# A two-layer graph kernel on one core: another order on every engine and in the transfer queue, and the weights loaded at once

## The chip, the cores and the metric

The kernel runs on one core of a Trainium2 chip. The metric is the device time of one execution in microseconds (us). Three executions before the change took 2714.83 to 2717.85 us, the median is 2714.95 us. Engines: PE (TensorE, matmuls), DVE (VectorE), ACT (ScalarE), POOL (GpSimd), and SP, whose queue issues the transfers (DMAs).

## The reference

128 graphs of 128 nodes with 384 features pass two blocks. Cut to what matters:

```python
# block 0: attention masked by the graph, 12 heads of 32
q, k, v = (split_heads(x @ W + b) for W, b in ((Wq, bq), (Wk, bk), (Wv, bv)))
scores = where(adj > 0, q @ k.T / sqrt(32) + beta * adj, -9e15)
x = layernorm(x + softmax(scores) @ v)
# block 1: two graph layers
h = x
for l in range(2):
    u_left, u_right = h @ (h @ W_left[l].T).T / sqrt(384), h @ (h @ W_right[l].T).T / sqrt(384)
    u = u_left * triu(adj, 0) + u_right * triu(adj, 1).T
    e = exp(u) * adj
    h = relu(layer_norm(e / (e.sum(-1) + 1e-10) @ (h @ W_lin[l].T + b_lin[l]), ln_a[l], ln_b[l]))
x = layernorm(x + h)
```

## The kernel before

Two graphs make a group (`G = 2`), and 64 groups go through a software pipeline. A step of it works on seven groups at a time, each at another stage: `ahead` (group i+1), `now` (i), `behind` (i-1), `leaving` (i-2), `last` (i-3), `past` (i-4), `gone` (i-5). `schedule` runs steps -1 to 6 written out, a loop over steps 7 to 62, and steps 63 to 68 written out. Every engine has a `body` function that names its pieces of a step in the order in which that engine executes them. Nothing reorders them: an engine stands still at a piece until the semaphores which the piece waits for have come. The SP queue is one such order too.

Every product with a weight is three passes of matmuls (`split_product`, L957 to L959), since inputs and weights are split into a high part and a remainder. PE's pieces in a step: `make_qk` (three blocks of 18 matmuls, 128x256), `make_v` (2 of 9 matmuls, 128x384), `scores` (24 small matmuls for each graph, L1003), `attend` (24, L1016), and in both layers `make_n` (3 of 18 matmuls), `make_u` (48 small ones, L1042), `make_hlin` (2 of 9) and `context` (one product of 128x386 for each graph, L1061).

Between them: DVE adds the mask and takes the maximum (`bias_scores`), ACT takes exponentials (`exp_scores`), DVE transposes squares of 32 (`turn_probs`), and two transfers through memory finish the transposition: `park_probs` writes four pieces, `fetch_probs` reads them back for `attend`. The outputs of attention, `x1` (what block 0 gives) and `y` (layer 0 of block 1) take the same way (`park_o`/`fetch_o`, `park_x1`/`fetch_x1`, `park_y`/`fetch_y`). In a layer, `gate_u`, `add_u` (DVE), `exp_gates` (ACT) and `weigh` (DVE) make the attention matrix for `context`; `copy_hlin` (DVE) its other operand. After it come `sum_rows` (DVE), `make_z` (ACT), `z_stats` (DVE), `std1_power` (POOL), `make_y` (DVE), and for layer 1 `affine` (POOL), `add_x1`, `norm2` and `result` (DVE). `split_x` splits the next group's input on DVE (L703) and POOL (L483) and overwrites what `make_v` reads.

The eight PSUM banks are shared by a table, `BANK_TILES`. A piece of PE that takes a bank waits until the piece before it in that bank's list has been read out (`tile_before`, `emptied`).

The 27 chunks of the weights (128x384, 192 KB each) come in through eight places for staging. Nine of them are loaded and split before the first matmul. The other 18 follow in threes between the `bias_scores` and `exp_scores` of step 0: ACT loads them and makes the high part (L562), DVE the low part (L686).

Of the kernel before, what the change touches and what calls it, by code (L numbers as in the profile page):

```python
# [8 lines left out]
ALU = mybir.AluOpType  # L9
# [17 lines left out]
STAGES = 4 * G  # L27
# [18 lines left out]
    [Tile("v", (0,), 1)],  # L46
    [Tile("oT", (1,), 2), Tile("hlin", (1, 1), 5), Tile("v", (1,), 1), Tile("hlin", (1, 0), 4)],
    [Tile("oT", (0,), 2), Tile("n", (0, 0), 3), Tile("hlin", (0, 0), 3), Tile("ctx", (0, 0), 3), Tile("n", (1,
     2), 4)],
    [Tile("u", (1,), 5), Tile("ctx", (1, 1), 5), Tile("hlin", (0, 1), 3), Tile("n", (1, 1), 4)],  # L50
    [Tile("scores", (1,), 1), Tile("ctx", (1, 0), 5), Tile("ctx", (0, 1), 3), Tile("qk", (2,), 0),
     Tile("scores", (0,), 0)],
    [Tile("scores", (1,), 1), Tile("n", (0, 2), 3), Tile("qk", (0,), 0), Tile("scores", (0,), 0)],
    [Tile("scores", (1,), 1), Tile("n", (0, 1), 3), Tile("u", (0,), 3), Tile("n", (1, 0), 4), Tile("scores",
     (0,), 0)],
    [Tile("scores", (1,), 1), Tile("qk", (1,), 0), Tile("scores", (0,), 0)],
# [26 lines left out]
def residual_graph_blocks(nc, xT, x, adj, adjT, w, bqk_cols, bv_rows, beta_col, blin_rows, ln0_cols,  # L83
                          ln1_rows, out):
    ctx = ExitStack()
    with ctx:
# [167 lines left out]

        consts_loaded = sem("consts_loaded")
        stage_loaded = [sem(f"stage_loaded{s}") for s in range(STAGES)]
# [79 lines left out]
        def _(sp):  # L336
# [95 lines left out]

            load_weights(sp, 0, CHUNKS0)

            def body(ahead, now, behind, leaving, last, past, gone):
                if ahead: load_xT(ahead)
                if ahead: load_adj0(ahead)
                if behind: park_o(behind, 0)
                if behind: park_o(behind, 1)
                if behind: fetch_o(behind, 0)  # L440
                if last: fetch_y(last)
                if behind: fetch_o(behind, 1)
                if last: load_adj1(last, 1)
                if leaving: keep_x1(leaving)
                if gone: store(gone)
                if now: load_x(now)
                if now: park_probs(now, 0)
                if past: load_x1(past)
                if behind: park_x1(behind)
                if now: park_probs(now, 1)  # L450
                if behind: load_adj1(behind, 0)
                if now: fetch_probs(now, 0)
                if behind: fetch_x1(behind)
                if now: fetch_probs(now, 1)
                if leaving: park_y(leaving)
# [5 lines left out]
        def _(pool):  # L461
# [14 lines left out]
            pool.wait_ge(consts_loaded, 96)  # L476
# [57 lines left out]
            def body(ahead, now, behind, leaving, last, past, gone):  # L534
                if leaving: x1T_low(leaving, 0)
                if leaving: x1T_low(leaving, 1)
                if gone: rstd2_power(gone)
                if leaving: gates(leaving, 0)
                if ahead: split_x(ahead)
# [5 lines left out]
                if past: affine(past, 1)  # L545
                if leaving: std1_power(leaving, 0)
# [4 lines left out]
        def _(act):  # L551
            act.dma_start(bqk[:], bqk_cols).then_inc(consts_loaded, 16)
            act.dma_start(bv[:], bv_rows).then_inc(consts_loaded, 16)
            act.dma_start(beta[:], beta_col).then_inc(consts_loaded, 16)
# [4 lines left out]
            def w_high(c0, c1):  # L559
                for c in range(c0, c1):  # L560
                    act.wait_ge(stage_loaded[c % STAGES], 16 * (c // STAGES + 1))
                    nc.scalar.activation(w_hi[:, c // FB, c % FB], stage[c % STAGES], ACT.Identity) \  # L562
                        .then_inc(w_hi_ready, 1)

            def more_weights(g, part):

                if g.first:
                    c0 = CHUNKS0 + part * CHUNKS_PART
                    load_weights(act, c0 + CHUNKS_PART if part else c0, min(c0 + 2 * CHUNKS_PART, CHUNKS))
                    w_high(c0, c0 + CHUNKS_PART)  # L570

            w_high(0, CHUNKS0)
# [73 lines left out]
            def body(ahead, now, behind, leaving, last, past, gone):  # L646
                if now: copy_qk(now, 2)
                if leaving: x1T_high(leaving, 0)
                if leaving: x1T_high(leaving, 1)
                if past: exp_gates(past, 1)  # L650
                if leaving: copy_n(leaving, 0, 0)
                if now: exp_scores(now, 0, 0)
                if now: more_weights(now, 0)
                if now: exp_scores(now, 0, 1)
# [489 lines left out]
```

## Time and profile before

| | before |
|---|---|
| median of 3 executions | 2714.95 us |
| profiled execution, its time | 2730.03 us |
| profiled execution, its span | 2728.2 us |
| PE busy | 2501.1 us (92% of the span) |
| DVE busy | 2293.6 us (84%) |
| ACT busy | 1412.5 us (52%) |
| POOL busy | 1016.2 us (37%) |
| share of DMA engines busy, queue of SP | 64.0% |

The profiled execution is 15.1 us above the median. Busy time is counted per engine; time between two instructions of an engine is idle. The granted PE clock is at full speed except in the first and the last stretches.

### The profile page before, as it was taken

How to read it: one execution, taken by the hardware profiler on the slowest of the kernel's cores; microseconds unless marked ns; L12 is line 12 of the kernel's file. 1: busy time of each engine (PE TensorE's matmuls, PEld its weight loads, DVE VectorE, ACT ScalarE, POOL GpSimd, SP SyncE). 2: the span in 40 equal slices, each digit the busy share in tenths (PEclk: the TensorE clock that was granted, in tenths of full speed). 3: DMA queues.
4: the chain of work that ended last, by engine and by line, in shares of the span. 5: the costliest groups of instructions: out<-in, count | busy, mean ns of one | idle time of the engine just before them, and what ended most of it. 6: DMA issues, size and time to landing. Idle time of an engine off the chain costs nothing.

```text
span 2728.2 us, 84775 instructions
## 1 busy us (share of the span) xinstructions
PE 2501.1 (92%) x26624; PEld 2315.2 (85%) x26624; DVE 2293.6 (84%) x7900; ACT 1412.5 (52%) x4764; POOL 1016.2 (37%) x1163
## 2 busy tenths in 40 slices
PE   3799999999999999999999999999999999999986
PEld 3688889888888888888898888888888898898875
DVE  3678898898888888898898898898898898898875
ACT  4454554554554554554555554555555565465442
POOL 0133343443343443443443433433433443343343
PEclk7899999999999999999999999999999999999998
DMA  4667667667666667666667666666666666666652
GB/s 139 181 195 215 196 191 215 200 183 214 192 188 210 205 181 215 200 182 208 203 185 214 201 184 211 200 185 211 201 185 211 202 194 207 197 194 214 189 160 72
DMA packets 373446, 527.25 MB, mean 193 GB/s; under 512 B 107408, under 2 KB 299408, under 8 KB 373392
## 3 DMA queue, kind: packets, MB, share of 16 engines
q1 hardware_dynamic: 369936, 522.03, 64.0%
q10 hardware_dynamic: 3456, 4.53, 0.5%
q8 instruction: 30, 0.49, 0.1%
q14 instruction: 24, 0.20, 0.0%
HBM read 299.90 MB, written 226.49 MB: 193 GB/s over the span
## 4 chain that ended last, share of the span: by engine, by line
PE 42%; DVE 22%; DMA 19%; SPq 10%; issue 6%; ACT 1%; DVEq 0%; POOL 0%; ACTq 0%; POOLq 0%
DMA probsT<-probs_area 17%; PE ps L957 10%; PE ps L958 10%; PE ps L959 10%; PE ps L1042 5%; SPq L373 5%; DVE gated L811 4%; DVE scored L744 4%; PE ps L1061 3%; DVE att L823 2%; PE ps L1003 2%; PE ps L1016 2%; DVE u L818 2%; DVE hlin L829 2%; DVE turned L800 2%
## 5 line engine op out<-in xcount | busy, mean ns | idle before, releaser
L957 PE MATMUL ps<-hT_hi,w_lo 128*128 128x256 f32 x2304 | 665.7, 289 | 7.4 <-POOL hT_lo L519 5.8
L958 PE MATMUL ps<-hT_lo,w_hi 128*128 128x256 f32 x2304 | 646.0, 280 | 0.0
L959 PE MATMUL ps<-hT_hi,w_hi 128*128 128x256 f32 x2304 | 645.3, 280 | 0.0
L592 ACT ACTIVATE scored<-scored,neg_max 128x128 f32<-128x128 f32 x1536 | 594.2, 395 | 58.1 <-DVE inv_sum L757 48.2
L957 PEld LDWEIGHTS ps<-hT_hi,w_lo 128*128 128x128 f32 x2304 | 434.9, 189 | 18.1 <-issue 7.1
L958 PEld LDWEIGHTS ps<-hT_lo,w_hi 128*128 128x128 f32 x2304 | 434.9, 189 | 8.7 <-issue 0.3
L959 PEld LDWEIGHTS ps<-hT_hi,w_hi 128*128 128x128 f32 x2304 | 434.0, 188 | 0.0
L733 DVE CUSTOM_DVE_ANT_0 scored<-ps,bias 128x128 f32<-128x128 f32 x1536 | 339.1, 287 | 67.5 <-PE ps L1003 65.6
L483 POOL TENSOR_TENSOR xT_lo<-xT_raw,xT_hi 128x768 fp32r<-128x768 f32 x64 | 124.9, 1951 | 677.4 <-DVE xT_hi L703 677.4
L618 ACT ACTIVATE u<-u 128x256 f32<-128x256 f32 x128 | 53.6, 418 | 594.5 <-DVE u L818 594.5
L957 PE MATMUL ps<-xT_hi,w_lo 128*128 128x256 f32 x1152 | 328.2, 285 | 33.0 <-POOL xT_lo L483 33.0
L612 ACT ACTIVATE nT<-ps 128x512 f32<-128x512 f32 x384 | 221.2, 591 | 247.9 <-PE ps L959 247.5
L958 PE MATMUL ps<-xT_lo,w_hi 128*128 128x256 f32 x1152 | 327.7, 284 | 0.0
L959 PE MATMUL ps<-xT_hi,w_hi 128*128 128x256 f32 x1152 | 326.3, 283 | 0.0
L512 POOL TENSOR_TENSOR hT_lo<-x1T,hT_hi 128x384 fp32r<-128x384 f32 x128 | 125.0, 997 | 532.2 <-ACT hT_hi L605 532.2
L592 ACT ACTIVATION_READ_ACCUMULATOR scored<-scored,neg_max 128x1 f32 x1536 | 297.6, 194 | 0.0
L811 DVE TENSOR_TENSOR gated<-ps,gate 32x320 f32<-32x320 f32 x512 | 249.3, 487 | 56.4 <-PE ps L1042 50.7
L957 PE MATMUL ps<-w_hi,hT_lo 128*128 128x384 f32 x768 | 290.0, 378 | 0.3 <-DVE hlin L829 0.3
L829 DVE TENSOR_TENSOR hlin<-ps,blin 128x384 f32<-128x384 f32 x256 | 140.1, 547 | 170.0 <-PE ps L959 167.9
L959 PE MATMUL ps<-w_hi,hT_hi 128*128 128x384 f32 x768 | 258.8, 337 | 0.0
L958 PE MATMUL ps<-w_lo,hT_hi 128*128 128x384 f32 x768 | 257.8, 336 | 0.0
L957 PEld LDWEIGHTS ps<-xT_hi,w_lo 128*128 128x128 f32 x1152 | 219.5, 191 | 33.8 <-issue 17.3
(84 smaller groups left out, 5867.1 us busy)
## 6 DMA issues: line engine op xcount, KB each, us to landing
probs_area<-scored SPq DMA_DIRECT2D x512, 192.0 KB, 3.1
probsT<-probs_area SPq DMA_DIRECT2D x128, 768.0 KB, 6.8
xT_raw<-in_xT SPq DMA_DIRECT2D x64, 384.0 KB, 6.5
adj<-in_adj SPq DMA_DIRECT2D x192, 128.0 KB, 2.9
x_nat<-in_x SPq DMA_DIRECT2D x64, 384.0 KB, 2.9
o_area<-turned SPq DMA_DIRECT2D x512, 48.0 KB, 1.7
o<-o_area SPq DMA_DIRECT2D x128, 192.0 KB, 2.5
x1T_area<-turned SPq DMA_DIRECT2D x256, 96.0 KB, 1.9
```

What stands on the lines that cost most here:

```text
L373: sp.dma_start(area[:, :, i].rearrange("j k e -> k j e"), src[i * SQ:(i + 1) * SQ]) \
L483: nc.gpsimd.tensor_tensor(xT_lo[:], xT_raw[:], xT_hi[:].bitcast(F32), ALU.subtract) \
L512: nc.gpsimd.tensor_tensor(hT_lo[0][:, :, cols].rearrange("p f (a q) -> p a f q", q=SQ), x1T[:, :, b], hT_hi[0][:, :, cols].rearrange("p f ...
L592: last = nc.scalar.activation(scored[:, b, :, n], scored[:, b, :, n], ACT.Exp, bias=neg_max[:, b, n:n + 1], scale=-1.0, accum_out=row_sum[ ...
L612: nc.scalar.activation(nT[:, p].rearrange("p b s n -> p s b n"), ps[tile][:, :].rearrange("p (s b n) -> p s b n", s=2, b=G), ACT.Identity) ...
L733: last = nc.vector.tensor_tensor_reduce(out=scored[:, b, :, n], in0=ps[tiles[h]][:, blk * N:(blk + 1) * N].rearrange("p (c q) -> p c q", q ...
L811: last = nc.vector.tensor_tensor(gated[rows].rearrange("p b s n -> p b (s n)")[:, :, cols], u_ps[rows, :, cols], gate[l][rows].rearrange(" ...
L829: nc.vector.tensor_tensor(hlin[:, b, 0:D], ps[tile][:, 0:D], blin[:, l], ALU.add) \
L957: nc.tensor.matmul(out_, a_lo, b_hi, start=start, stop=False)
L958: nc.tensor.matmul(out_, a_hi, b_lo, start=False, stop=False)
L959: return nc.tensor.matmul(out_, a_hi, b_hi, start=False, stop=stop)
L1042: last = nc.tensor.matmul(tile[a * SQ:(a + 1) * SQ, b * GN + cols.start:b * GN + cols.stop], hT[:, a, b, p], nT[:, p, b].rearrange("p s n ...
```

## The change

The pieces and their instructions stay. What changes:

- the order of the pieces in all five `body` functions. Several pieces also move to another step: `attend` now handles group `now` instead of `behind`, `make_u` of layer 1 handles `last` instead of `past`, both `scores` are those of `ahead`, `bias_scores` of `ahead` stands at the end of a DVE step, `make_y` and `turn_y` of layer 0 handle `last`.
- the table of the PSUM banks: `v` 0, `qk` 1 and `u` of layer 0 now share a bank, `qk` 0 shares one with `u` of layer 1, and `scores` use banks 0 to 3.
- the weights: all 27 chunks have a place of their own in tiles that are used later (`probsT`, `turned`, `x1T`, and so on). SP's queue loads the even chunks, ACT's the odd ones, at once. A wait counts a whole weight of three chunks. The first matmul waits for six chunks instead of nine. DVE makes the low part of all others before the first `bias_scores`. `fetch_probs` of group 0 waits until the last low part is made, as the chunks lie in its place.

```diff
-    [Tile("v", (0,), 1)],
+    [Tile("n", (0, 1), 3), Tile("hlin", (0, 0), 3), Tile("scores", (0,), 0), Tile("scores", (1,), 0)],
...
+    [Tile("n", (0, 0), 3), Tile("hlin", (1, 1), 5), Tile("n", (1, 0), 4), Tile("ctx", (0, 0), 3), Tile("oT",
+     (1,), 1)],
+    [Tile("qk", (0,), 0), Tile("hlin", (0, 1), 3), Tile("n", (1, 2), 4), Tile("u", (1,), 4)],
...
         def load_weights(engine, c0, c1):
-            for c in range(c0, c1):
-                if c >= STAGES:
-                    engine.wait_ge(w_lo_ready, c - STAGES + 1)
-                engine.dma_start(stage[c % STAGES], w[:, c // FB, c % FB, :]) \
-                    .then_inc(stage_loaded[c % STAGES], 16)
+            for c in range(c0, c1, 2):
+                engine.dma_start(stage[c], w[:, c // FB, c % FB, :]).then_inc(stage_loaded[c // FB], 16)
...
+                if g.first:
+                    sp.wait_ge(w_lo_ready, CHUNKS)
...
             def more_weights(g, part):
                 if g.first:
-                    w_low(CHUNKS0 + part * CHUNKS_PART, CHUNKS0 + (part + 1) * CHUNKS_PART)
+                    w_low((CHUNKS_QK, CHUNKS1)[part], (CHUNKS1, CHUNKS)[part])
...
             def body(ahead, now, behind, leaving, last, past, gone):
-                if behind: attend(behind, 0)
-                if behind: attend(behind, 1)
-                if past: make_u(past, 1)
-                if now: scores(now, 1)
-                if past: make_hlin(past, 1, 1)
-                if leaving: make_n(leaving, 0, 0)
                 if now: make_v(now, 0)
                 if now: make_v(now, 1)
+                if past: make_hlin(past, 1, 0)
+                if leaving: make_n(leaving, 0, 0)
                 if leaving: make_n(leaving, 0, 1)
                 if leaving: make_n(leaving, 0, 2)
+                if ahead: make_qk(ahead, 0)
+                if past: make_hlin(past, 1, 1)
+                if leaving: make_hlin(leaving, 0, 0)
+                if ahead: make_qk(ahead, 1)
                 if past: context(past, 1, 0)
                 if past: context(past, 1, 1)
-                if leaving: make_hlin(leaving, 0, 0)
+                if ahead: make_qk(ahead, 2)
                 if leaving: make_u(leaving, 0)
+                if now: attend(now, 0)
+                if ahead: scores(ahead, 0)
                 if leaving: make_hlin(leaving, 0, 1)
-                if ahead: make_qk(ahead, 0)
                 if last: make_n(last, 1, 0)
+                if last: make_n(last, 1, 1)
                 if leaving: context(leaving, 0, 0)
                 if leaving: context(leaving, 0, 1)
-                if last: make_n(last, 1, 1)
-                if ahead: make_qk(ahead, 1)
                 if last: make_n(last, 1, 2)
-                if ahead: make_qk(ahead, 2)
-                if last: make_hlin(last, 1, 0)
-                if ahead: scores(ahead, 0)
+                if ahead: scores(ahead, 1)
+                if now: attend(now, 1)
+                if last: make_u(last, 1)
```

How the rows stand on the engines is shown at three places, all in a full step. First DVE, from the split of the next input (`CAST xT_hi`) on. Before:

```order
L703 CAST xT_hi<-xT_raw 128x768
L770 TENSOR_TENSOR res<-res,x_nat 128x384
L722 TENSOR_TENSOR v<-ps,bv 128x384
L776 BN_STATS stats<-res 128x6 x2
L779 BN_AGGR mv<-stats 128x2 x2
L782 TENSOR_SCALAR var<-mv 128x2
L744 STREAM_TRANSPOSE scored<-scored 128x1536
```

And now:

```order
L714 CAST xT_hi<-xT_raw 128x768
L881 STREAM_TRANSPOSE y<-y 128x4x96 x2
L887 SCALAR_TENSOR_TENSOR res<-res,x_kept 128x384
L894 BN_STATS stats<-res 128x6 x2
L897 BN_AGGR mv<-stats 128x2 x2
L900 TENSOR_SCALAR var<-mv 128x2
L755 STREAM_TRANSPOSE scored<-scored 128x1536
L822 TENSOR_TENSOR gated<-ps,gate 32x2x160 x4
```

The pieces `turn_y`, `add_x1` and `norm2` now stand between the split and `turn_probs`, and `gate_u` of layer 1 (`gated`) behind it.

Second DVE again, around `add_u`, `weigh` and `copy_hlin` of layer 0 (`u`, `att`, `hlin`). Before:

```order
L811 TENSOR_TENSOR gated<-ps,gate 32x2x160 x4
L853 TENSOR_SCALAR den<-std 128x2
L856 RECIPROCAL inv<-den 128x2
L865 TENSOR_SCALAR y<-z,mv,inv 128x384 x2
L818 TENSOR_TENSOR u<-gated 128x256
L800 STREAM_TRANSPOSE turned<-x 128x4x96
L829 TENSOR_TENSOR hlin<-ps,blin 128x384
L823 TENSOR_TENSOR att<-u,adj_0 128x256
```

And now (four rows of `bias_scores` also stand between `gated` and the division in front of this piece):

```order
L876 TENSOR_SCALAR y<-z,mv,inv 128x384 x2
L829 TENSOR_TENSOR u<-gated 128x256
L744 ISA scored,neg_max<-ps,bias 128x4x32
L744 ISA neg_max 128x1
L744 ISA scored,neg_max<-ps,bias 128x4x32
L744 ISA neg_max 128x1
L744 ISA scored,neg_max<-ps,bias 128x4x32
L744 ISA neg_max 128x1
L744 ISA scored,neg_max<-ps,bias 128x4x32
L744 ISA neg_max 128x1
L762 STREAM_TRANSPOSE turned<-ps 128x384
L834 TENSOR_TENSOR att<-u,adj_0 128x256
```

`make_y` of layer 1 still stands right ahead of `add_u`; `bias_scores` and `turn_o` moved in between `add_u` and `weigh`, and `copy_hlin` behind `weigh`.

Third the queue of SP around the two `fetch_probs` (`probsT<-probs_area`). Before:

```order
L373 DMA x1T_area<-turned 32x4x192 x4
L373 DMA probs_area<-scored 32x4x384 x4
L357 DMA adj_0<-in_adjT 128x256
L358 DMA adj_0<-in_adj 128x256
L377 DMA probsT<-probs_area 128x1536
L377 DMA x1T<-x1T_area 128x768
L377 DMA probsT<-probs_area 128x1536
```

And now:

```order
L378 DMA probs_area<-scored 32x4x384 x4
L382 DMA h1T<-y_area 128x768
L362 DMA adj_1<-in_adjT 128x256
L363 DMA adj_1<-in_adj 128x256
L382 DMA probsT<-probs_area 128x1536
L439 DMA out<-res 128x768
L378 DMA probs_area<-scored 32x4x384 x4
L378 DMA x1T_area<-turned 32x4x192 x4
L382 DMA probsT<-probs_area 128x1536
L382 DMA x1T<-x1T_area 128x768
```

The first `fetch_probs` moved ahead of the second `park_probs`. It now stands behind `load_adj1(last, 1)`, which waits for `weigh(past, 1)`, where before it stood behind `load_adj1(behind, 0)`, which waits for `weigh(leaving, 0)`.

## Rows read from the trace of the kernel before

**Rows 1.** Busy time by stretch: us, busy us (x instructions) of each engine, clock, DMA.

```profile
0.00:172.00 172.00, 104.87 (x963) 97.38 (x964) 94.67 (x346) 74.97 (x272) 25.10 (x34) 0.82 0.58 171
172.00:2600.00 2428.00, 2304.16 (x24805) 2137.39 (x24804) 2113.80 (x7333) 1299.67 (x4404) 940.57 (x1069) 1.00 0.67 199
2600.00:2728.20 128.20, 92.04 (x860) 80.48 (x858) 85.08 (x223) 37.91 (x89) 50.57 (x60) 0.91 0.37 109
```

**Rows 2.** Waits of PE: line <- releaser: us in total, times, longest us.

```profile
PE ps L1016 <- DMA probsT<-probs_area: 110.2, 68, 7.0
PE ps L1061 <- issue: 41.9, 46, 2.3
PE ps L957 <- POOL xT_lo L483: 33.0, 3, 17.3
PE ps L1003 <- DVE neg_max L733: 12.3, 1, 12.3
```

**Rows 3.** Timeline of PE in one step: start, us, instruction, count, idle before.

```profile
1403.23 0.86 PE L1016 MATMUL ps<-probsT,v 128*32 128x128 f32 x24 [0.77 <-DMA probsT<-probs_area]
1403.88 1.84 PE L1042 MATMUL ps<-nT,h1T 128*32 128x160 f32 x48
1405.65 0.95 PE L1003 MATMUL ps<-qkT 32*128 32x128 f32 x24
1406.53 0.44 PE L957 MATMUL ps<-w_hi,hT_lo 128*128 128x384 f32 x1
...
1408.22 0.28 PE L957 MATMUL ps<-hT_hi,w_lo 128*128 128x256 f32 x1
...
1410.33 0.34 PE L957 MATMUL ps<-w_hi,xT_lo 128*128 128x384 f32 x1
...
1417.74 1.46 PE L1061 MATMUL ps<-hlin,att 128*128 128x386 f32 x4
```

**Rows 4.** Timeline of DVE in the same step.

```profile
1402.16 0.29 DVE L733 CUSTOM_DVE_ANT_0 scored<-ps,bias 128x128 f32<-128x128 f32 x1 [0.70 <-PE ps L1003]
...
1404.70 1.04 DVE L751 STREAM_TRANSPOSE turned<-ps 128x384 f32<-128x384 f32 x2
...
1414.46 0.56 DVE L703 CAST xT_hi<-xT_raw 128x768 fp32r<-128x768 f32 x1
...
1422.62 1.99 DVE L811 TENSOR_TENSOR gated<-ps,gate 32x320 f32<-32x320 f32 x4
...
1425.14 0.87 DVE L865 TENSOR_SCALAR y<-z,mv,inv 128x384 f32<-128x384 f32 x2
1425.92 1.24 DVE L818 TENSOR_TENSOR u<-gated 128x256 f32<-128x256 f32 x1
...
1428.16 1.13 DVE L823 TENSOR_TENSOR att<-u,adj 128x256 f32<-128x256 f32 x1
1429.22 1.76 DVE L744 STREAM_TRANSPOSE scored<-scored 128x1536 f32<-128x1536 f32 x1
...
1436.94 1.01 DVE L883 BATCH_NORM_STATS2 stats<-res 128x6 f32<-128x384 f32 x2
```

**Rows 5.** Timeline of POOL in the same step.

```profile
1415.26 1.95 POOL L483 TENSOR_TENSOR xT_lo<-xT_raw,xT_hi 128x768 fp32r<-128x768 f32 x1 [10.14 <-DVE xT_hi L703]
...
1425.79 1.10 POOL L529 TENSOR_TENSOR res<-y,ln 128x384 f32<-128x384 f32 x1 [2.39 <-DVE y L865]
```

**Rows 6.** DVE line L818: duration ns min/median/max, first and last start us.

```profile
L818 DVE TENSOR_TENSOR u<-gated x128: 418/423/1247, 125.3 to 2710.8; 128x256 f32<-128x256 f32 x128
```

**Rows 7.** Page, transfers: count, KB each, median us from issue to landing.

```profile
probsT<-probs_area SPq DMA_DIRECT2D x128, 768.0 KB, 6.8
```

**Rows 8.** The low part of a chunk (groups by line: busy, mean ns, idle before).

```profile
L686 DVE TENSOR_TENSOR w_lo<-z,w_hi 128x384 fp32r<-128x384 f32 x8 | 4.2, 555 | 11.5 <-ACT w_hi L562 11.5
```

**Rows 9.** Transfers in the first 16 us.

```profile
DMA packets 2448, 3.28 MB, mean 205 GB/s; under 512 B 656, under 2 KB 2064, under 8 KB 2448
```

**Rows 10.** The chain that ended last, around step time 1436.

```profile
1436.02 8.05 DMA probsT<-probs_area
```

More of the change, by code:

```diff
@@ L253, in residual_graph_blocks @@
         out_ready = events("out_ready", G)
+        consts0_loaded = sem("consts0_loaded")
         consts_loaded = sem("consts_loaded")
-        stage_loaded = [sem(f"stage_loaded{s}") for s in range(STAGES)]
+        stage_loaded = [sem(f"stage_loaded{which}") for which in range(NW)]
         w_hi_ready = sem("w_hi_ready")
@@ L475, in _ @@
             nc.gpsimd.sem_inc(pool_consts, 1)
[L476 removed]
+            pool.wait_ge(consts_loaded, 48)
             def split_x(g):
@@ L897, in body @@
             def body(ahead, now, behind, leaving, last, past, gone):
-                if past: copy_hlin(past, 1, 0)
-                if now: bias_scores(now, 0, 0)
-                if now: more_weights(now, 0)
-                if now: bias_scores(now, 0, 1)
-                if now: more_weights(now, 1)
-                if now: bias_scores(now, 0, 2)
-                if now: more_weights(now, 2)
-                if behind: turn_o(behind, 0)
-                if behind: turn_o(behind, 1)
-                if past: gate_u(past, 1)
@@ L908, in body @@
-                if now: bias_scores(now, 1, 0)
-                if now: more_weights(now, 3)
-                if now: bias_scores(now, 1, 1)
-                if now: more_weights(now, 4)
-                if past: add_u(past, 1)
+                if now: bias_scores(now, 1, 1)
+                if behind: turn_o(behind, 1)
+                if behind: scale_o(behind, 0)
+                if now: bias_scores(now, 1, 2)
+                if last: make_y(last, 0)
+                if ahead: split_x(ahead)
@@ new lines, in body @@
+                if ahead: more_weights(ahead, 0)
+                if last: turn_y(last, 0)
+                if last: turn_y(last, 1)
+                if gone: add_x1(gone, 1)
+                if gone: norm2(gone)
+                if now: turn_probs(now, 0)
+                if past: gate_u(past, 1)
+                if behind: scale_o(behind, 1)
+                if ahead: make_bias(ahead)
+                if ahead: more_weights(ahead, 1)
+                if past: add_u(past, 1)
+                if behind: add_x(behind, 0)
@@ L913, in body @@
+                if past: copy_hlin(past, 1, 0)
+                if now: copy_v(now, 0)
+                if behind: add_x(behind, 1)
+                if past: weigh(past, 1)
+                if behind: norm0(behind)
                 if past: copy_hlin(past, 1, 1)
-                if now: bias_scores(now, 1, 2)
-                if now: more_weights(now, 5)
-                if past: weigh(past, 1)
-                if behind: scale_o(behind, 0)
+                if now: copy_v(now, 1)
                 if gone: result(gone)
-                if behind: add_x(behind, 0)
@@ L920, in body @@
-                if behind: scale_o(behind, 1)
-                if ahead: split_x(ahead)
-                if behind: add_x(behind, 1)
-                if now: copy_v(now, 0)
-                if behind: norm0(behind)
-                if now: turn_probs(now, 0)
+                if now: turn_probs(now, 1)
+                if behind: make_x1(behind)
                 if past: sum_rows(past, 1, 0)
                 if past: sum_rows(past, 1, 1)
-                if behind: make_x1(behind)
+                if leaving: copy_hlin(leaving, 0, 0)
@@ L929, in body @@
                 if behind: turn_x1(behind, 0)
-                if leaving: copy_hlin(leaving, 0, 0)
+                if behind: turn_x1(behind, 1)
                 if past: z_stats(past, 1)
                 if leaving: gate_u(leaving, 0)
+                if ahead: bias_scores(ahead, 0, 0)
                 if past: make_y(past, 1)
                 if leaving: add_u(leaving, 0)
-                if behind: turn_x1(behind, 1)
+                if ahead: bias_scores(ahead, 0, 1)
+                if now: turn_o(now, 0)
@@ L936, in body @@
+                if leaving: weigh(leaving, 0)
                 if leaving: copy_hlin(leaving, 0, 1)
-                if leaving: weigh(leaving, 0)
-                if now: turn_probs(now, 1)
+                if ahead: bias_scores(ahead, 0, 2)
                 if leaving: sum_rows(leaving, 0, 0)
@@ L942, in body @@
                 if leaving: z_stats(leaving, 0)
-                if now: copy_v(now, 1)
-                if ahead: make_bias(ahead)
-                if leaving: make_y(leaving, 0)
-                if leaving: turn_y(leaving, 0)
-                if leaving: turn_y(leaving, 1)
-                if past: add_x1(past, 1)
-                if past: norm2(past)
+                if ahead: bias_scores(ahead, 1, 0)
             schedule(dve.Fori, body)
```

144 lines of the change are left out of this document (76 added, 68 removed).

## The prediction, made before the result was known

> **What bounds the kernel now.** I read the busy times by stretch first. In the 2428 us between 172 and 2600 us PE is busy for 2304.2 us, 95% [rows 1]. The stretch holds 59.5 steps (the view of L1061 alone counts 476 of its products there, 8 in a step). So a step takes 2428 / 59.5 = 40.8 us, PE works 38.7 us of it and stands still for 2.08 us, 124 us in all. DVE is busy for 2113.8 / 59.5 = 35.5 us of a step. The clock is full, so there is nothing to be had from it here. Ahead of this stretch PE idles for 172 - 104.9 = 67 us, behind it for 36 us. All a new order can give is in these 227 us; the matmuls stay.
>
> The waits of PE, read next, name three kinds [rows 2]. `attend` waits for the fetch of the probabilities: 110.2 us, in nearly every step, about 1.5 us each. `context` waits 41.9 us in 46 places, named "issue"; what it needs last is `weigh` of layer 0, which in the step shown ends at 1428.16 + 1.13 = 1429.29 [rows 4], so I put these waits down to it. The last two, 33.0 us for `xT_lo` and 12.3 us for the scores, are from the start, where DVE and ACT convert weights.
>
> **The step, part by part.** I lay PE's new order out from the first `make_v` of a step (0 us) without a wait. Lengths are distances between starts [rows 3]: `attend` 0.65 to 0.9 us, `make_u` 1.77, `scores` 0.88, nine matmuls of 384 columns 1.6 (1.69 behind a change of shape; `make_v` taken as the same), eighteen of 256 columns 2.11 (`make_qk` blocks have the same shape), the two `context` about 1.3 with what follows them. That gives: `make_v` to 3.2, `make_hlin` to 4.7, three `make_n` to 11.1, `make_qk` 0 to 13.2, two `make_hlin` to 16.4, `make_qk` 1 to 18.5, `context` of layer 1 to 19.8, `make_qk` 2 to 22.0, `make_u` to 23.75, `attend` 0 to 24.65, `scores` 0 to 25.5, `make_hlin` to 27.2, two `make_n` to 31.4, `context` of layer 0 to 32.7, `make_n` to 34.8, then `scores` 1, `attend` 1, `make_u` to 38.4. With the branch it is 38.7 us, the busy time above.
>
> Now what each piece waits for.
>
> 1. The two `attend`. Both had to come at a step's start; now they come at 23.75 and 35.7. The chain of the first: `turn_probs` ends at 9.5 (point 2), four writes; but then the fetch stands in SP's queue behind `load_adj1(last, 1)`, which waits for `weigh` of layer 1. DVE reaches that at about 15.6 (gate 11.5, then `scale_o` 0.8, the mask 0.7, `add_u` 0.35, four pieces of 0.47, `weigh` 0.35). Two issues and the registers take 1.5 us, the fetch starts near 17.2. A fetch lands 6.8 us after issue (median) [rows 7], at 24.0. PE arrives at 23.75 plus the 0.5 us of point 2. So 0.0 to 0.4 us is left of the 1.5; I take 0. The second `attend` has over 3 us to spare.
>
> 2. `make_qk` 0. Its bank now waits for `gate_u` of layer 1. DVE's `split_x` waits for both `make_v` (3.3) and starts at 3.4. Behind it: cast 0.47, `turn_y` 0.96 (two transposes of the shape of `turn_o`, 1.04 to the end of the second), `add_x1`, `norm2` 1.4 (its two statistics 1.01, the rest small), `turn_probs` 1.7, `gate_u` 2.0 [rows 4]. `add_x1` reads two tensors in SBUF while POOL is at `xT_lo`, which takes 1.95 us [rows 5]. With no collision `gate_u` ends at 3.4 + 0.47 + 0.96 + 0.5 + 1.4 + 1.7 + 2.0 = 10.4, before PE comes at 11.1. But `add_u`, an operation of that kind, takes 423 ns as a rule and up to 1247 [rows 6], and it took 1.24 us where `affine` was at work on POOL (from 1425.79 on) [rows 4, 5]. Then `add_x1` ends with POOL's operation at 6.1 + 0.3, and `gate_u` at 11.5. PE waits 0.5 us. I take 0.5, bounds 0 and 1.0.
>
> The Trainium skill, page "SBUF — State Buffer", section "SBUF: two separate sides", states the reason: a DVE operation with two inputs in SBUF and a GpSimd operation take turns at an exclusive lock, and the loser stands still for the whole instruction. By that rule the wait is the 0.5 us, by free sharing it would be none; the 1.24 us against 0.42 us agree with the rule.
>
> 3. `context` of layer 0. `make_u` ends at 23.75 + 0.5. `z_stats` of layer 1 stands ahead of `gate_u` on DVE and comes up to 0.3 us late, since ACT must first do `h1_high`, `relu_h1` and `make_z`. From there DVE: `gate_u` 2.0, `bias_scores` 0.85 (a third of 1404.70 - 1402.16), `make_y` 1.2, `add_u` 1.2 beside `affine`, `bias_scores` 0.85, `turn_o` 0.5, `weigh` 0.35 to 1.1 (it took 1.13), `copy_hlin` 0.47 [rows 4]. The first product needs all but the last: 24.5 + 2.0 + 0.85 + 1.2 + 1.2 + 0.85 + 0.5 + 0.7 = 31.8, and the second 32.3. PE comes at 31.4 + 0.5 = 31.9. Both products run at 0.3 to 0.6 us after their time. I take 0.5; bounds 0 (no collision) and 1.5 (both collide in full, ACT late).
>
> 4. The rest has room. `context` of layer 1 at 18.5 has its `hlin` at 17.5 and its bank (`v` of graph 1) at 18.0. `scores` 0 needs `copy_qk` 2 on ACT, behind the same `relu_h1` and `make_z`, at about the time PE comes: 0, bounds 0 and 0.5. DVE's work of a step, 35.8 us with 1 us of collisions, fits in 39.7.
>
> A step then takes 38.7 + 1.0 = 39.7 us instead of 40.8. Over 59.5 steps: 59.5 x 1.08 = 64 us less.
>
> **The start.** All 27 chunks, the input and the constants are 6.8 MB; before, 3.28 MB came in during the first 16 us [rows 9], and as nothing lands in the first 3 us and the last at about 15, that is some 280 GB/s; so the last (the adjacency of group 0, behind all weights in SP's queue) lands at about 27 us; between 20 and 27. PE begins after six chunks instead of nine, each 0.46 us of DVE, and with less ahead of it in the queues: at 13.6 instead of 17.3 us. It ends `make_qk` at 21.3. But DVE makes the mask only after 27 us, then twelve low parts of 0.47 us [rows 8], and its first `bias_scores` starts at 33.5: 13.5 us idle. Then steps 0 and 1 each have a serial chain, split, scores, exponentials (4.7 us), turn, write, fetch 6.8 us: I lay out 13.2 and 12 us idle, and 3 us in steps 2 and 3. Sum 13.6 + 13.5 + 13.2 + 12 + 3 = 55 us instead of 67: 12 us less, bounds 25 less and 10 more.
>
> The skill's page "DMA: Bandwidth & Descriptors", section "Issuing engines are not separate DMA queues", says that two issuing engines save issue time alone, as they share the 16 engines. By it the 27 us stand, with two independent paths they would be near 15, and the first `bias_scores` would come some 6 us sooner.
>
> **The end.** In step 63 no `make_qk` hides the fetch any more, so `attend` waits some 6 us (4.8 us before, in two pieces); for the last group's layer 1 the transfers of `y` are uncovered a little longer. I take 2 us more, bounds -4 and +8.
>
> **The sum.** 64 + 12 - 2 = 74 us less than the profiled span: 2728.2 - 74 = 2654. The profiled execution took 2730.0 us, the median of the runs shown is 15.1 lower, so 2715 - 74 = 2641 us.
>
> **Rivals.** (a) PE never waits in the full steps: ACT and DVE run a little ahead of my layout, and `add_x1` misses POOL. 60 us more come off: 2581. For it: each of my two waits is 0.5 us, of the size of my rounding. Against it: both rest on collisions seen in the trace.
>
> (b) Slower than before: the first fetch. It is now bound to `weigh` of layer 1 through SP's queue, and PE reaches `attend` within 0.3 us of its landing. Every us of lateness is 60 us in all. A fetch that goes in company took 8.05 us [rows 10], which gives 1.1 us of wait, and 2641 + 65 = 2706. If DVE also comes 1 us late to `weigh`, the wait is 2.1 us and the time 2766. It decides from a landing over 1.25 us after PE's arrival. Against it: the write and `h1T` ahead of the fetch are long through, and behind it the queue only has a store.
>
> (c) The waits just change place: another piece of DVE or ACT in the middle of the step costs the 1 us that I count as gained; only the start gains. 2705. For it: DVE has to meet four deadlines in a step, with under 1 us of room at three of them.
>
> **Chances.** Forecast 0.62, (a) 0.13, (b) 0.11, (c) 0.14. The forecast's own range is 2610 to 2670. The range for 8 in 10 reaches from 2590, short of (a)'s centre, to 2708, over (c)'s. A change within 0.2% (5 us) is about what a measurement of this kernel cannot tell from none. Faster: forecast, (a), most of (c) and a little of (b), 0.86. Within 0.2%: 0.04. Slower: 0.10.
>
> **What would show it.** Right: a step of 39.7 us between 200 and 2500 us; waits of PE named at `make_qk` 0 (released by `gated`) and at `context` of layer 0, and next to none at `attend`; the first `bias_scores` at 33 us; `add_x1` above 1 us long. Wrong: waits at `attend` in full steps (b); a wait of over 1 us in a place I called roomy (c); a step under 39 us (a). If the weights land well before 20 us, the start is mis-sized.

## The result and the profile after

The changed kernel takes 2573.76 us (median of 4 executions, 2572.75 to 2575.03) against 2714.89 us: a ratio of 0.948 with an interval of 0.946 to 0.950. That is 141 us less, where 74 were forecast, and below the range. The profiled execution took 2574.2 us, its span is 2572.5 us, 155.7 less than the 2728.2 of before.

Busy times by stretch, first before in a window of its own, then after:

```profile
200.00:2400.00 2200.00, 2086.51 (x22437) 1935.51 (x22439) 1917.30 (x6636) 1176.63 (x3983) 854.13 (x970) 1.00 0.67 199
```

```profile
0.00:200.00 200.00, 145.10 (x1547) 135.00 (x1548) 128.50 (x504) 98.35 (x356) 41.80 (x53) 0.93 0.64 194
200.00:2400.00 2200.00, 2179.63 (x23609) 2048.97 (x23608) 2019.48 (x6986) 1236.97 (x4213) 902.90 (x1024) 1.00 0.69 210
2400.00:2572.00 172.00, 144.88 (x1472) 131.10 (x1470) 136.89 (x412) 69.25 (x197) 74.28 (x87) 0.94 0.48 148
```

In the middle PE now stands still for 20 us of 2200, before for 113. The waits of PE after (line, releaser: total, times, longest):

```profile
PE ps L964 <- POOL xT_lo L494: 30.5, 3, 25.2
PE ps L1072 <- issue: 22.2, 42, 1.8
PE ps L1014 <- DVE neg_max L744: 12.9, 3, 5.4
PE ps L1027 <- DMA probsT<-probs_area: 7.6, 3, 3.6
PE ps L964 <- POOL hT_lo L530: 5.4, 2, 5.1
```

`attend` (L1027) waited 68 times for 110.2 us in [rows 2]; now 3 times, 7.6 us, all before 200 us. The fetch itself lands in 4.4 us instead of the 6.8 of [rows 7], and on the chain of work that ended last PE has 91%, where it had 42%. The page's row for the transfer, then the rows for the chain, before and after:

```profile
probsT<-probs_area SPq DMA_DIRECT2D x128, 768.0 KB, 4.4
```

```profile
PE 42%; DVE 22%; DMA 19%; SPq 10%; issue 6%; ACT 1%; DVEq 0%; POOL 0%; ACTq 0%; POOLq 0%
PE 91%; DVE 3%; DMA 2%; issue 1%; ACT 1%; POOL 1%; SPq 0%; ACTq 0%; POOLq 0%; DVEq 0%
```

The one wait left in full steps is that of `context` of layer 0 (L1072). One such step in the timeline: the first fetch in SP's queue, then PE at `attend` 0 and at that product:

```profile
1414.99 0.33 SPq L382 DMA_DIRECT2D probsT<-probs_area  x1
...
1422.61 0.84 PE L1027 MATMUL ps<-probsT,v 128*32 128x128 f32 x24
...
1430.85 1.54 PE L1072 MATMUL ps<-hlin,att 128*128 128x386 f32 x4 [0.51 <-issue]
```

The fetch was issued at 1414.99 and in the trace lands at 1419.42; PE wants it at 1422.61, so 3.2 us are to spare.

**Where 155.7 us went.** I cut both spans at the cast `xT_hi` of two groups. Up to the first cut the profiled time is 230.2 before and 202.3 after: -27.9. The 57 steps to the second cut took 40.77 us each and take 38.68: -118.9. From there to the end it is 174.2 and 165.3: -8.9. The steps after are of two kinds, not a spread: 38.13 to 38.22 us (16 of the 57) or 38.90 to 38.93 us (37 of them). In the longer kind `context` waits its 0.51 us, in the shorter it doesn't.

### The profile page after: what moved, and what is told of

Its sections match the earlier page's. It is cut to its first block, busy times and chain, and to the rows that moved or that the text cites. A ratio compares the mean times of both kernels' runs of the same rounds, so it can differ in the third digit from the quotient of the medians.

```text
span 2572.5 us, 84893 instructions
## 1 busy us (share of the span) xinstructions
PE 2469.6 (96%) x26624; PEld 2315.1 (90%) x26624; DVE 2284.9 (89%) x7900; ACT 1404.6 (55%) x4764; POOL 1019.0 (40%) x1163
## 4 chain that ended last, share of the span: by engine, by line
PE 91%; DVE 3%; DMA 2%; issue 1%; ACT 1%; POOL 1%; SPq 0%; ACTq 0%; POOLq 0%; DVEq 0%
PE ps L964 24%; PE ps L965 23%; PE ps L966 23%; PE ps L1053 8%; PE ps L1072 7%; PE ps L1014 4%; PE ps L1027 4%; ACT scored L601 1%; DMA probsT<-probs_area 0%; DVE scored L744 0%; DMA ln<-in_ln 0%; SPq L378 0%; DVE scored L755 0%; DVE gated L822 0%; DMA h1T<-y_area 0%
## 5 line engine op out<-in xcount | busy, mean ns | idle before, releaser
L964 PE MATMUL ps<-hT_hi,w_lo 128*128 128x256 f32 x2304 | 662.6, 288 | 5.4 <-POOL hT_lo L530 5.4
L744 DVE CUSTOM_DVE_ANT_0 scored<-ps,bias 128x128 f32<-128x128 f32 x1536 | 351.9, 285 | 110.7 <-PE ps L1014 85.6
L964 PEld LDWEIGHTS ps<-hT_hi,w_lo 128*128 128x128 f32 x2304 | 433.1, 188 | 15.4 <-issue 6.8
L499 POOL TENSOR_TENSOR rstd<-var,half 128x2 f32<-128x2 f32 x128 | 88.4, 690 | 844.0 <-DVE var L900 498.1
L621 ACT ACTIVATE nT<-ps 128x512 f32<-128x512 f32 x384 | 227.3, 593 | 302.1 <-PE ps L966 301.8
L964 PE MATMUL ps<-xT_hi,w_lo 128*128 128x256 f32 x1152 | 342.9, 298 | 31.2 <-POOL xT_lo L494 30.5
L601 ACT ACTIVATION_READ_ACCUMULATOR scored<-scored,neg_max 128x1 f32 x1536 | 290.0, 189 | 0.0
L964 PE MATMUL ps<-w_hi,hT_lo 128*128 128x384 f32 x768 | 265.3, 345 | 0.0
L964 PEld LDWEIGHTS ps<-xT_hi,w_lo 128*128 128x128 f32 x1152 | 217.7, 189 | 40.1 <-issue 26.1
L755 DVE STREAM_TRANSPOSE scored<-scored 128x1536 f32<-128x1536 f32 x128 | 227.2, 1775 | 3.3 <-ACT scored L601 3.3
L965 PEld LDWEIGHTS ps<-xT_lo,w_hi 128*128 128x128 f32 x1152 | 217.7, 189 | 8.0
```

The costliest lines, as they stand in the source:

```text
L601: last = nc.scalar.activation(scored[:, b, :, n], scored[:, b, :, n], ACT.Exp, bias=neg_max[:, b, n:n + 1], scale=-1.0, accum_out=row_sum[ ...
L621: nc.scalar.activation(nT[:, p].rearrange("p b s n -> p s b n"), ps[tile][:, :].rearrange("p (s b n) -> p s b n", s=2, b=G), ACT.Identity) ...
L744: last = nc.vector.tensor_tensor_reduce(out=scored[:, b, :, n], in0=ps[tiles[h]][:, blk * N:(blk + 1) * N].rearrange("p (c q) -> p c q", q ...
L755: nc.vector.transpose(squares, squares).then_inc(probs_turned.sem, 1)
L964: nc.tensor.matmul(out_, a_lo, b_hi, start=start, stop=False)
L965: nc.tensor.matmul(out_, a_hi, b_lo, start=False, stop=False)
```

## The experiments

The runs were made on several chips. The kernel before took 2714.9 us on the first and 2730.8 to 2740.4 us on the others; the changed kernel took 2573.8 us on the first and 2581.6 us on the last (ratios 0.948 and 0.942). So 8 us between two kernels on different chips can't be told from a difference of the chips. The two lengths of a step are the same on all of them, within some 0.1 us, and I compare these first.

**Load and order apart.** First the old order with the old banks and the old queue, and only the new loading (every chunk at once, and the low parts ahead of the first `bias_scores`). Its core, against the kernel before:

```diff
-            for c in range(c0, c1):
-                if c >= STAGES:
-                    engine.wait_ge(w_lo_ready, c - STAGES + 1)
+            for c in range(c0, c1, 2):
```

> The order, the tiles of the PSUM banks and the queue of before, with the new loading of the weights alone (all chunks at once, places of their own, low parts ahead of the first bias_scores). Theory O (the order gives nearly all): the steps stay at 40.8 us, the first matmul comes at about 25 us as in the changed kernel, but the two 12 us holes of PE before 60 us shrink: 2690 to 2712 us. Rival L (the loading gives a large share of the 141 us, since the start was held up by weights): under 2670 us.

Measured: 2727.0 us against 2730.8, ratio 0.9981 (0.9964 to 0.9999). The loading alone gives 4 us in the medians, 0 to 10 by the interval, which is hardly to be told from none. In the old order the first matmul comes at 25.1 us, and `attend` still waits 117.2 us and `context` 48.4 us:

```profile
PE ps L1029 <- DMA probsT<-probs_area: 117.2, 69, 5.9
PE ps L1074 <- issue: 48.4, 52, 2.2
```

Then the reverse, the loading and `more_weights` of before and all else new. The end of PE's body, against the kernel before:

```diff
-                if last: make_hlin(last, 1, 0)
-                if ahead: scores(ahead, 0)
+                if ahead: scores(ahead, 1)
+                if now: attend(now, 1)
+                if last: make_u(last, 1)
```

> The new order, tiles of the banks and queue, with the old loading of the weights (nine chunks first, then threes between bias_scores of the first group). Theory O: steps of 38.6 us as in the changed kernel, and 3 to 25 us more at the start: 2577 to 2600 us. Rival L: above 2620 us.

Measured: 2595.3 us, ratio 0.9505 (0.9489 to 0.9521). The order brings nearly all of the gain. But this kernel has no step of 38.13 us: 53 of its steps take 38.90, and `context` waits 60 times. Of the 21 us by which its span is longer than that of the changed kernel, 12 are in the full steps (18 more waits), 7 in the start and 2 in the end. The loading is worth the 7 us, or 9.5 us against the changed kernel as it ran on the last chip. Why a wait comes or stays away is the subject of the fourth and fifth experiments.

**The wait that I had forecast at `make_qk` 0.** It didn't come. On POOL the changed order has `rstd2_power(gone)` ahead of `split_x(ahead)`, and so `xT_lo` starts behind `add_x1` (L887 on DVE), not beside it:

```profile
1403.81 0.52 DVE L887 SCALAR_TENSOR_TENSOR res<-res,x_kept 128x384 f32<-128x384 f32 x1
...
1405.82 0.69 POOL L499 TENSOR_TENSOR rstd<-var,half 128x2 f32<-128x2 f32 x1 [8.19 <-DVE var L900]
1406.47 1.85 POOL L494 TENSOR_TENSOR xT_lo<-xT_raw,xT_hi 128x768 fp32r<-128x768 f32 x1
```

POOL waits for `var` of `norm2`, which DVE makes after `add_x1`, and only then goes on to `xT_lo`. The third experiment turns the two pieces round:

```diff
-                if gone: rstd2_power(gone)
                 if ahead: split_x(ahead)
+                if gone: rstd2_power(gone)
```

> The changed kernel, but on POOL split_x(ahead) stands ahead of rstd2_power(gone), the order that my prediction assumed without looking. Theory P (port collision as predicted): POOL starts xT_lo right behind the cast, add_x1 of DVE grows from 0.52 us to about 1.7 us, gate_u of layer 1 ends 1.1 us later and PE waits some 0.3 to 0.5 us at make_qk 0 in each step: 2590 to 2612 us. Rival N (the bank of make_qk 0 has room all the same, or the later DVE has no effect): within 5 us of 2573.8.

Measured: 2625.2 us, ratio 0.9617 (0.9601 to 0.9633), above the 2590 to 2612 us expected. A step takes 39.57 us on the mean, near the 39.7 of my forecast. DVE and POOL now run as I had laid them out, with `add_x1` at 1.65 us, and PE waits at `make_qk` (L964, for `gated`) and at `context`. The timeline, then the waits:

```profile
1427.91 1.85 POOL L494 TENSOR_TENSOR xT_lo<-xT_raw,xT_hi 128x768 fp32r<-128x768 f32 x1 [5.57 <-DVE xT_hi L714]
...
1428.53 1.65 DVE L887 SCALAR_TENSOR_TENSOR res<-res,x_kept 128x384 f32<-128x384 f32 x1
```

```profile
PE ps L1072 <- issue: 27.8, 52, 1.8
PE ps L964 <- DVE gated L822: 22.9, 58, 0.6
```

The mechanism was right as a mechanism and its premise wrong. It is larger than expected: two waits of 0.4 and 0.5 us make a step 1.44 us longer than 38.13, so each costs about 0.27 us beyond its idle time.

**The wait at `context`.** In a step of 38.90 and in one of 38.13 us, `add_u` (L829), POOL's `affine` (L540) beside it and the product, the longer one first:

```profile
1427.23 1.10 POOL L540 TENSOR_TENSOR res<-y,ln 128x384 f32<-128x384 f32 x1 [2.98 <-DVE y L876]
1427.38 1.24 DVE L829 TENSOR_TENSOR u<-gated 128x256 f32<-128x256 f32 x1
...
1466.13 1.44 POOL L540 TENSOR_TENSOR res<-y,ln 128x384 f32<-128x384 f32 x1 [2.98 <-DVE y L876]
1466.27 0.42 DVE L829 TENSOR_TENSOR u<-gated 128x256 f32<-128x256 f32 x1
...
1469.08 1.51 PE L1072 MATMUL ps<-hlin,att 128*128 128x386 f32 x4
```

The two operations collide in every step, and either DVE loses 0.82 us or POOL loses 0.34 us. What decides between the two, the trace doesn't tell: unrounded, POOL starts 0.136 to 0.140 us ahead in most steps of either kind. If DVE loses, `weigh` is late and PE waits: in the 57 steps `add_u` takes 1.24 us in 41, and `context` waits in these 41 and in no other. The fourth kernel gives `weigh` time: one `bias_scores` goes behind it.

```diff
-                if ahead: bias_scores(ahead, 0, 1)
                 ...
                 if leaving: copy_hlin(leaving, 0, 1)
+                if ahead: bias_scores(ahead, 0, 1)
```

> The changed kernel, but on DVE bias_scores(ahead, 0, 1) stands behind copy_hlin(leaving, 0, 1), so weigh of layer 0 comes 0.85 us sooner. Theory F (a wait of PE costs its idle time and another quarter of a us in pipeline fill and drain that the profile counts as busy): the 38 waits of 0.51 us at context go and all steps take 38.13 us instead of 38.13 or 38.90: 38 x 0.77 = 29 us less, 2545 us. Rival I (a wait costs its idle time alone): 20 us less, 2554 us. Rival M (the wait moves to scores 1 or another piece): 2565 to 2580 us.

Measured: 2543.6 us, ratio 0.932 (0.930 to 0.934). 54 of its 57 steps take 38.15 us, though DVE still loses 60 of 62 collisions, and PE has no gap at all in the same window:

```profile
200.00:2400.00 2200.00, 2200.00 (x23971) 2074.41 (x23970) 2044.30 (x7075) 1246.42 (x4268) 915.95 (x1038) 1.00 0.70 214
```

This also corrects a term of the sum: the work of a step in which PE never waits is 38.15 us, not 38.7. The fifth kernel leaves `bias_scores` where it was and removes the collision:

```diff
+                if leaving: add_u(leaving, 0)
                 if past: make_y(past, 1)
-                if leaving: add_u(leaving, 0)
```

> The changed kernel, but on DVE add_u(leaving, 0) stands ahead of make_y(past, 1) instead of right behind it, so it runs before affine on POOL can start. Theory P (port: in the steps of 38.90 us POOL's affine gets ahead of add_u and holds it for 1.24 us, in those of 38.13 us add_u gets ahead, 0.42 us): add_u takes 0.42 us in every step, the waits of context go, all steps 38.13 us, 2545 us. Rival Q (the 1.24 us are add_u's own or from the wait on gate_u's semaphore): add_u stays at 1.24 us and the time within 5 us of 2573.8.

Measured: 2547.5 us, ratio 0.932 (0.931 to 0.934), steps of 38.2 us; `add_u` never meets `affine` (minimum, median, longest in ns):

```profile
L829 DVE TENSOR_TENSOR u<-gated x128: 417/420/524, 120.5 to 2528.4; 128x256 f32<-128x256 f32 x128
```

Either cure, more room or no collision, ends the wait. Together with the 41 steps above, that shows the collision as its cause.

**The start.** PE's first matmul came at 25.2 us, not at 13.6. POOL holds it: `xT_lo` of the first group waits for a constant, which ACT's queue loads behind 13 of the chunks. ACT issues 19 transfers in all, to 12.67 us, before its first high part.

```profile
11.83 0.84 ACTq L570 DMA_DIRECT2D ln<-in_ln  x1
12.70 1.28 ACT L575 ACT_TABLE_LOAD   x1 [12.70 <-issue]
13.99 3.42 ACT L575 ACTIVATE w_hi<-probsT 128x384 fp32r<-128x384 f32 x8
...
23.27 1.80 POOL L494 TENSOR_TENSOR xT_lo<-xT_raw,xT_hi 128x768 fp32r<-128x768 f32 x1 [20.96 <-DMA ln<-in_ln]
```

The sixth kernel lets POOL wait for the constants only ahead of its first `affine`:

```diff
-            pool.wait_ge(consts_loaded, 48)
...
+                if g.first:
+                    pool.wait_ge(consts_loaded, 48)
```

> The changed kernel, but POOL waits for the constants blin, ln0 and ln1 ahead of its first affine and not ahead of its first split_x. Theory W (the start hangs on that wait: xT_lo could start at 18.0 us and starts at 23.3): first matmul at 19.9 instead of 25.2 us, and 5.3 us less in all: 2568.5 us. Rival X (the low parts of the other weights on ACT and DVE hold the start anyway): first matmul sooner, but less than 2 us less: 2572 to 2574 us.

Measured: 2579.0 us (2573.3 to 2583.0), ratio 0.944 (0.941 to 0.948): no gain that can be told, and neither of the two times expected. The first matmul came at 23.64 us, 1.6 us sooner, not at 19.9. POOL started 5.6 us sooner, but beside DVE's low parts it took 5.80 instead of 1.80 us:

```profile
17.53 1.02 DVE L695 TENSOR_TENSOR w_lo<-probsT,w_hi 128x384 fp32r<-128x384 f32 x2
17.70 5.80 POOL L493 TENSOR_TENSOR xT_lo<-xT_raw,xT_hi 128x768 fp32r<-128x768 f32 x1 [15.39 <-DVE xT_hi L715]
...
21.28 0.55 DVE L695 TENSOR_TENSOR w_lo<-nT,w_hi 128x384 fp32r<-128x384 f32 x1
```

The seventh takes the issues from ACT; SP's queue loads all chunks:

```diff
-            for c in range(c0, c1, 2):
+            for c in range(c0, c1):
...
-            load_weights(act, 1, CHUNKS_QK)
...
-            load_weights(act, CHUNKS_QK + 1, CHUNKS)
```

> The changed kernel, but SP's queue alone loads all 27 chunks; ACT's issues only the constants. Theory A (what two queues cost: ACT issues until 12.7 us before its first high part): ACT starts at 6 to 7 us, the constants land by 12 us, the first matmul comes at 13 to 15 us, the last chunk lands 1 to 4 us later than at 21.2 us: 5 to 11 us less, 2563 to 2569 us. Rival B (two queues load faster, so one queue costs): last chunk later than 26 us and 2576 us or more.

Measured: 2572.6 us, ratio 0.941 (0.940 to 0.943), between the two ranges expected. The first matmul came at 16.37 us, and the start is 7.5 us shorter, although the last chunk lands at 22.55 instead of 21.24 us. Against the changed kernel on the first chip it gave 4.2 us back in the full steps, through more waits at `context`, and 2.8 us at the end, so that 0.6 us of the span were left. The tenth kernel below tests this reading:

```profile
PE ps L1070 <- issue: 25.4, 48, 1.8
PE ps L962 <- POOL xT_lo L494: 21.6, 3, 16.4
```

**The fetch's place in the queue.** The eighth kernel puts the first `fetch_probs` back behind the second `park_probs`, in SP's queue alone:

```diff
-                if now: fetch_probs(now, 0)
                 if gone: store(gone)
                 if now: park_probs(now, 1)
+                if now: fetch_probs(now, 0)
```

> The changed kernel, but in SP's queue fetch_probs(now, 0) stands behind park_probs(now, 1), closer to its place before. Theory S (the place of the fetch in the queue took away the 1.5 us waits of attend, and has 3.2 us of room now): it is issued 6.7 us later, lands 3.5 us after PE comes to attend, and as the wait of context is then covered, each step grows by about 3.4 us: 42.0 us and 2740 to 2790 us. Rival R (the fetch has more room than the trace shows, the gain came from PE's order): under 2620 us.

Measured: 2939.9 us, ratio 1.076 (1.074 to 1.078). This is the rival "first fetch late" made real, and it costs nearly twice what was expected, above the 2740 to 2790 us: 364 us of span, 5.7 us a step. The wait is 293.6 us in 64 steps, 4.6 us each; the fetch now takes 6.2 us from issue to landing (median) instead of 4.4. Behind it PE runs slower: the granted clock is 0.96 from 200 to 2400 us, and in the step shown `attend` and `scores` take 1.51 and 1.67 us instead of 0.84 and 0.95. The waits at `context` are gone. What PE's own later `attend` would give without the new place of the fetch has no run. A step in the timeline, then the wait in all:

```profile
1399.97 0.51 SPq L382 DMA_DIRECT2D probsT<-probs_area  x1
...
1406.23 1.51 PE L1027 MATMUL ps<-probsT,v 128*32 128x128 f32 x24 [4.45 <-DMA probsT<-probs_area]
1407.67 1.67 PE L1014 MATMUL ps<-qkT 32*128 32x128 f32 x24
```

```profile
PE ps L1027 <- DMA probsT<-probs_area: 293.6, 64, 9.3
```

**Together.** The last set ran on one chip, where the kernel before took 2740.4 us: the changed kernel again, the edits of the fourth and the seventh together, and with these the edit of the sixth.

> The changed kernel once more, for the chip of this set. 2570 to 2582 us by every theory. Its steps of 38.13 and 38.90 us should be mixed again, 36 to 50 of the longer kind; if the mix moves, its time moves by 0.77 us for each step that changes its kind.

> Both edits: bias_scores(ahead, 0, 1) behind copy_hlin(leaving, 0, 1), and all chunks issued by SP. Theory A (the start is bound by ACT's own issues, and its gain of 7.5 us was only eaten by more waits at the context of layer 0): with those waits gone the 7.5 us stay, steps 38.15 us, 2543.6 - 7.5 = 2536 us, 2533 to 2539. Rival B (the earlier first matmul is given back at the first scores, since the last chunk lands 1.3 us later in one queue): 2541 to 2545.

> The kernel before this one, and POOL's first xT_lo does not wait for the constants. Theory A: POOL's operation was stretched beside DVE's low parts when it started at 17.7 us; with the first matmul now bound by ACT's high part at about 16.4 us, POOL starts at about 15 us while DVE is at the same low parts, is stretched again, and nothing comes off: 2534 to 2540 us. Rival B (POOL slips in ahead of DVE's low parts): 2 us less than the kernel before this one.

Measured: 2581.6 us, ratio 0.942 (0.940 to 0.944); 2536.3 us, ratio 0.926 (0.924 to 0.928); and 2536.4 us, ratio 0.926 (0.924 to 0.928). The ninth misses its mix: no step is of the shorter kind (`context` waits 59 times), and DVE loses 61 of 62 collisions. Its full steps take 10.8 us more than on the first chip, its span 10.7 us; the medians are 8 us apart. The tenth is where it was expected: 45 us faster than the changed kernel on the same chip, and with the eleventh the fastest of all. Its first matmul is at 16.16 us, and no later wait eats that gain, as those at `context` are gone. The eleventh adds nothing, as expected, but not for the reason given: with the constants loaded early POOL was not waiting for them any more in the tenth, and its `xT_lo` is not stretched in the eleventh either (2.05 us). The tenth's rows, then the eleventh's:

```profile
14.04 1.98 POOL L494 TENSOR_TENSOR xT_lo<-xT_raw,xT_hi 128x768 fp32r<-128x768 f32 x1 [11.74 <-DVE xT_hi L712]
16.16 0.55 PE L962 MATMUL ps<-xT_hi,w_lo 128*128 128x256 f32 x1 [16.16 <-POOL xT_lo L494]
```

```profile
14.46 2.05 POOL L493 TENSOR_TENSOR xT_lo<-xT_raw,xT_hi 128x768 fp32r<-128x768 f32 x1 [12.16 <-DVE xT_hi L713]
```

## Why the prediction was wrong in size

The sign and the main mechanism were right: the waits for the fetch went, and one of half a microsecond at `context` stayed. The forecast gain was half of the measured one. Of the 82 us that the profiled span fell beyond the forecast, 58 are in the full steps, 16 in the start, 11 in the end (they sum to 85 because a full step counted 59.5 times in the forecast and 57 times here).

- **The work of a step, 38.7 us, was mis-sized: 38.15.** I divided PE's busy time [rows 1] by the steps. But one matmul overlaps the next (at full clock 0.28 us long, 0.12 us apart), and around a wait the overlap is lost while the time still counts as busy. The steps of the changed kernel show it. With a wait of 0.51 us a step is 0.77 us longer, and the same matmuls are busy for 38.39 us instead of 38.12. The rows of such a step and of one without a wait:

```profile
1402.38:1441.28 38.90, 38.39 (x418) 36.04 (x417) 36.23 (x124) 21.71 (x76) 15.73 (x18) 1.00 0.69 209
1441.28:1479.40 38.12, 38.12 (x418) 35.95 (x417) 34.99 (x123) 21.80 (x76) 16.23 (x18) 1.00 0.70 213
```

  Before the change a step had 1.7 waits on the mean (102 in the 59.5 steps), which at 0.27 us each is an estimate of 0.46 us; that the old order carried just this is not shown, and 0.1 us stays open. Taking the waits away gives back more than their idle time: 0.55 x 57 = 31 us.
- **Point 2, the wait at `make_qk` 0, is the step that failed.** I checked DVE's order, not POOL's. The collision needs `xT_lo` to start right behind the cast, and POOL's new order puts a piece with a later release ahead of it. The third experiment, with that one piece turned round, has the wait and my 39.7 us step. Another 0.5 x 57 = 28 us. The two make 59 us, close to the 58.
- **Point 3, the wait at `context`, held:** 0.5 us forecast, 0.51 measured, in 41 of the 57 steps. It costs 0.77 us with its drain, 0.53 us on the mean over 57 steps. That its size came out right is in part luck. My layout has PE there at 31.9 us into the step and `weigh` done at 31.8, which by itself leaves no wait for the first product; the 0.5 us was taken on top, between the bounds. In the trace `weigh` is done at 31.9, but PE is there at 31.3, since the 0.5 us of point 2 didn't come. What I had not seen is that the collision goes one way or the other from step to step.
- **Point 1, no wait at `attend`, held**, but with 3.2 us to spare instead of 0. The landing was taken at the old median of 6.8 us. It was 4.4 us, and DVE ended `weigh` of layer 1 at 14.8 us into the step instead of 15.6. The duration of the fetch goes with the order, not with the loading: the median is 7.1 us in the first experiment and 4.5 us in the second. The eighth experiment, with 6.2 us and a wait in each step, shows that the place in the queue is needed for the gain.
- **The start.** Idle time ahead of the full steps is 54.9 us where 55 was forecast, but through two errors that cancel: the first matmul came at 25.2 us instead of 13.6 (missed: the constants that POOL waits for, and the 19 transfers that ACT issues ahead of its first high part), and the serial chain of steps 0 and 1 cost less (5.4 and 3.6 us at longest at `scores` and `attend`). The chunks had all landed at 21.2 us, not 27 (the transfers ran at some 375 GB/s over the last 7 us, where I had 280), yet the first `bias_scores` came at 37.5 us, not at 33.5. DVE waits there for ACT's high parts, of which the later ones stand behind `copy_qk`:

```profile
30.77 1.50 DVE L694 TENSOR_TENSOR w_lo<-nT,w_hi 128x384 fp32r<-128x384 f32 x3 [7.84 <-ACT w_hi L575]
...
37.48 0.28 DVE L744 CUSTOM_DVE_ANT_0 scored<-ps,bias 128x128 f32<-128x128 f32 x1
```

  The rows up to the first cut, before and after, say where the 27.9 us went:

```profile
0.00:230.20 230.20, 160.02 (x1601) 148.75 (x1602) 141.67 (x532) 102.58 (x366) 44.40 (x56) 0.87 0.60 178
0.00:202.30 202.30, 147.40 (x1560) 137.30 (x1561) 129.95 (x512) 100.65 (x368) 41.80 (x53) 0.93 0.64 195
```

  Idle time fell by 15.3 us, 3 more than forecast, and PE's busy time by 12.6 us, for which the sum had no term. Part of this can be the clock: a mean of 0.82 over 172 us [rows 1] is about 62 us at half speed (1.2 GHz), one of 0.93 over 200 us about 28 us. Another part is that 41 fewer matmuls stand ahead of the cut. How the 12.6 us divide stays open, and so does what brought the clock up; after its first matmul the changed kernel has shorter gaps.
- **The end** was forecast 2 us worse and is 8.9 us better. I held that the last fetches are uncovered; after 2400 us no wait for a fetch is left, and the stretch keeps one wait of 5.1 us for `hT_lo` and one of 2.2 us at `context`.
- **Rivals.** (a), PE never waits, at 2581 us, comes nearest in time, and its sign, a step under 39 us, came too. But PE still waits in 41 of 57 steps: the time is near (a)'s by the mis-sized work, not by (a). The fourth kernel made it true, at 2544. (b) stayed away; the eighth kernel made it real. (c) did not occur: no other piece waits in full steps.

The Trainium skill, page "SBUF — State Buffer", section "SBUF: two separate sides", has it of a DVE operation with two inputs in SBUF and a GpSimd operation that whichever starts first holds the lock for its whole length, and that the other stands still. On the standing still the trace agrees: in the third kernel `add_x1` took 1.65 us beside `xT_lo`, against 0.52 us alone, and ended 0.42 us behind it. On who gets the lock the recorded starts don't bear the rule out: POOL's starts first, by 0.14 us, in steps of both kinds. The Trainium skill, page "DMA: Bandwidth & Descriptors", section "Issuing engines are not separate DMA queues", says that transfers issued by several engines share the same 16 DMA engines, so that more issuers save issue time alone. The trace agrees: with two issuers the last chunk landed at 21.24 us, with one at 22.55 us.

## What to carry to other kernels

Where a layout of one engine's order says that a wait or a collision comes, read the other engine's order as well, for the pieces ahead of the one that collides and what they wait for. Divide by a step without waits, not by busy time: each wait of PE costs about 0.27 us more here than its idle time. Where a gain at the start vanishes later, look at the steps: the remaining wait in them may hang on a collision that goes one way or the other, and a piece of 0.85 us moved out of the way was worth 30 us.

## What the runs showed of the hardware

- A collision of DVE and POOL on SBUF can go either way with the same recorded starts. With POOL 0.14 us ahead (0.22 in six of them), DVE took 1.24 us for 0.42 in 43 of 62 collisions of the changed kernel, and in the other 19 POOL took 1.44 us for 1.10. One way costs this kernel 0.77 us, the other nothing. DVE lost 44 of 62 in the kernel before, and 61 of 62 when the changed kernel ran on another chip, which had 59 waits at `context` instead of 42 and took 8 us more.
- POOL's operation against a row of DVE operations with two SBUF inputs lasted 5.80 us for 1.80. The row ended at 21.83 us and POOL at 23.50, 1.67 us later, as if it had stood still until the row was through.
- A matmul of 256 columns starts 0.12 us behind the one before it at full clock, and 0.21 us at PE's first ones. The profile's clock is at 1.00 there; that it was half is worked out from the ratio of 1.8, which matmuls of 384 columns also show, with 0.32 against 0.18 us, just where the clock row gives 0.50 (37 to 43 us). The spacing at the start, then in a full step:

```profile
25.56 0.41 PE L965 MATMUL ps<-xT_lo,w_hi 128*128 128x256 f32 x1
25.77 0.41 PE L966 MATMUL ps<-xT_hi,w_hi 128*128 128x256 f32 x1
...
1403.79 0.28 PE L965 MATMUL ps<-hT_lo,w_hi 128*128 128x256 f32 x1
1403.91 0.28 PE L966 MATMUL ps<-hT_hi,w_hi 128*128 128x256 f32 x1
```
